# A fused decoder layer on one core: softplus steps and query mask moved to PSUM operands, one product moved to GpSimd, and all engine orders rewritten

**Profile.** How to read it: one execution, slowest core, us unless ns; L and a number is a source line. 1 busy time by engine, 2 the same in 40 slices (tenths; PEclk the granted TensorE clock), 3 DMA queues, 4 the chain that set the end, 5 groups by cost and what they waited for, 6 DMA issues and landing times.

```text
span 260.4 us, 3882 instructions
## 1 busy us (share of the span) xinstructions
PE 223.2 (86%) x1458; PEld 158.4 (61%) x1458; DVE 180.0 (69%) x153; ACT 160.3 (62%) x310; POOL 160.2 (62%) x71
## 2 busy tenths in 40 slices
PE   8999709956999967889869798899899899988992
PEld 6777404534667433348737577687667677776881
DVE  1234899999997989988989999799996250004000
ACT  4077925493858855719885869899874728154113
POOL 4004999699959999999999499999460000000000
PEclk9999976996899997599985999999999999999998
DMA  6749235962400540523314422350000000000000
GB/s 216 290 131 316 84 145 167 392 268 84 142 24 0 166 161 1 159 86 113 133 59 137 130 81 83 72 193 2 0 3 0 24 0 3 3 0 20 0 3 20
DMA packets 7269, 25.44 MB, mean 98 GB/s; under 512 B 977, under 2 KB 1746, under 8 KB 7122
## 3 DMA queue, kind: packets, MB, share of 16 engines
q1 hardware_dynamic: 7250, 25.18, 28.0%
HBM read 24.52 MB, written 0.66 MB: 97 GB/s over the span
## 4 chain that ended last, share of the span: by engine, by line
PE 33%; DVE 22%; issue 17%; POOL 14%; ACT 7%; DMA 5%; SPq 0%; DVEq 0%; POOLq 0%; ACTq 0%
PE work L760 13%; DVE state L1091 8%; POOL prod L429 7%; POOL state L1228 7%; PE work L563 4%; ACT L792 3%; DVE qmask L437 3%; DMA b_buf<-bc_scratch 2%; DVE rest L1074 2%; DMA cw_row<-cw 2%; PE work L653 2%; DVE prod L1108 2%; PE work L710 2%; PE work L686 2%; PE work L670 1%
## 5 line engine op out<-in xcount | busy, mean ns | idle before, releaser
L1228 POOL TENSOR_TENSOR state<-du,b_buf 128x1024 f32<-128x1024 f32 x32 | 82.1, 2586 | 19.7 <-DMA b_buf<-bc_scratch 19.7
L429 POOL TENSOR_TENSOR prod<-state,c_buf 128x1024 f32<-128x1024 f32 x32 | 76.4, 2407 | 12.4 <-DVE state L1091 6.0
L1091 DVE TENSOR_TENSOR_SCAN state<-decay,state 128x1024 f32<-128x1024 f32 x32 | 72.1, 2276 | 6.4 <-POOL state L1228 4.5
L897 ACT ACTIVATE decay<-delta,neg_a 128x252 f32<-128x252 f32 x128 | 52.5, 459 | 15.6 <-DVE state L1091 13.5
L653 PE MATMUL work<-prod,mat 128*128 128x512 f32 x64 | 35.0, 691 | 10.3 <-DVE mat L1032 7.8
L792 ACT ACT_TABLE_LOAD x31 | 39.8, 1283 | 1.3 <-PEq L1296 0.7
L760 PE MATMUL work<-hid_a,mat 128*128 128x256 f32 x128 | 30.3, 391 | 1.1 <-DVE hid_a L1201 0.9
L760 PE MATMUL work<-hid_b,mat 128*128 128x256 f32 x128 | 29.3, 383 | 0.0
L653 PEld LDWEIGHTS work<-prod,mat 128*128 128x128 f32 x64 | 13.5, 220 | 25.5 <-issue 12.3
L760 PEld LDWEIGHTS work<-hid_a,mat 128*128 128x128 f32 x128 | 24.8, 197 | 5.7 <-issue 1.7
L760 PEld LDWEIGHTS work<-hid_b,mat 128*128 128x128 f32 x128 | 23.9, 190 | 4.8 <-issue 1.5
(11 more groups left out here) (134 smaller groups left out, 327.6 us busy)
## 6 DMA issues: line engine op xcount, KB each, us to landing
b_buf<-bc_scratch SPq DMA_DIRECT2D x16, 512.0 KB, 4.1
c_buf<-bc_scratch SPq DMA_DIRECT2D x16, 512.0 KB, 4.0
mat<-mats SPq DMA_DIRECT2D x1, 2560.0 KB, 10.5
...
```

Of the source, the lines that this page charges most:

```text
L429: engine.tensor_tensor(products(b, n), slot(s), c_buf[c % C_RING][:, states, None, :].broadcast_to([P, SG, CH, T]), ALU.mult).then_inc(don ...
L897: i = act_(decay[:, s % DA_RING, k, c, :].rearrange("p (s t) -> p s t", t=SEQ)[:, :, 1:], delta[b % KEEP][:, c, :].rearrange("p (s t) -> p ...
L1091: vec_.tensor_tensor_scan(h, decay[:, s % DA_RING, :, :, :].rearrange("p k c t -> p (k c t)"), h, 0.0, ALU.mult, ALU.add).then_inc(scanned, 1)
L1228: nc.gpsimd.tensor_tensor(slot(s), du[b % KEEP][:, None, :, :].broadcast_to([P, SG, CH, T]), b_buf[c % B_RING][:, states, None, :].broadca ...
```

**Timings so far.**

- median of 3 runs: 263.56 us (263.06 to 264.9)
- the profiled execution's own time: 262.27 us
- its span: 260.4 us
- TensorE matmul busy: 223.2 us, 86% of the span
- VectorE busy: 180.0 us, 69%
- ScalarE busy: 160.3 us, 62%, of which 31 function-table loads 39.8 us
- GpSimd busy: 160.2 us, 62%, all before 193 us
- mean granted TensorE clock: 0.937 of full

**Task.**

```
x = LN(x + mamba(x));  x = LN(x + cross_attention(x, ctx));  x = LN(x + ffn(x))

mamba:  xc    = silu(causal depthwise conv(x_proj W_in_i))       # 256 channels
        delta = softplus(dt W_dt + b_dt)
        h_t   = exp(delta_t * A) h_(t-1) + (delta_t * xc_t) B_t  # 16 states a channel
        y_t   = sum over states of h_t C_t, + D_skip * xc_t, gated, projected
attention: 16 heads of 8; q and k normalised per head, scores squared (no softmax)
ffn:    silu gate * up (512), two 512x512 layers with exact gelu, down to 128
```

**Modification.** Four edits and new orders:

1. For blocks 1 to 3 the exponential goes into the PSUM bank "dl", over the logits, and VectorE's two rest operations read it there; the logarithm is taken in place. So the exponential waits for pre, and the logarithm waits for the two rest operations. Block 0 keeps expo in SBUF.
2. The SBUF copy q is gone. VectorE makes qmask straight from the projection in PSUM, adding the bias and multiplying by the mask in one scalar_tensor_tensor.
3. du is a step of its own, on VectorE for block 0 and on GpSimd for blocks 1 to 3, with a semaphore of its own.
4. diag and s3_centre are made by ScalarE in prep3 (three 128x128 copies with a per-partition scale).
5. ORDER is new for all five engines; the steps in them are the same but for the new du steps and VectorE's prep2, which is gone.

```diff
+DU_ON = ("dve", "pool", "pool", "pool")
...
+        def exponential(b):
+
+            return expo[:, :, :] if b == 0 else tile(("dl", b))[:, :].rearrange("p (c t) -> p c t", c=CH)
+
         def soft_end_of(eng, engine, b):
 
             wait_emptied(eng, ("dl", b))
             if b >= KEEP:
                 eng.wait_ge(scanned, STEPS * (b - KEEP + 1))
-            engine.tensor_tensor(delta[b % KEEP][:, :, :], pre[:, :, :], rest[:, :, :], ALU.add).then_inc(soft_step, 1)
-            eng.wait_ge(soft_step, 2 * b + 1)
+            engine.tensor_tensor(delta[b % KEEP][:, :, :], pre[:, :, :], rest[:, :, :], ALU.add).then_inc(delta_ready, 1)
+
+        def scan_source_of(eng, engine, b):
+
+            eng.wait_ge(delta_ready, b + 1)
             if b >= KEEP:
                 eng.wait_ge(in_ready, STEPS * (b - KEEP + 1))
-            engine.tensor_tensor(du[b % KEEP][:, :, :], delta[b % KEEP][:, :, :], xc[b % XC_KEEP][:, :, :], ALU.mult).then_inc(soft_step, 1)
-
+            engine.tensor_tensor(du[b % KEEP][:, :, :], delta[b % KEEP][:, :, :], xc[b % XC_KEEP][:, :, :], ALU.mult).then_inc(du_ready, 1)
...
             def prep3():
+                act.wait_ge(loaded["win_z"], 16)
+                wait_filled(act, ("bfm",))
+                for c in range(CH):
+                    i = act_(diag[:, c, :], ident, ACT.Copy, scale=v("d_skip")[:, c:c + 1])
+                i.then_inc(diag_ready, 1)
+                act_(s3_centre[:, :], m("centre"), ACT.Copy, scale=v("s3")[:, 0:1]).then_inc(centre_ready, 1)
...
             def soft(b):
                 exp_ln()
                 act.wait_ge(soft_act, 3 * b + 1)
-                act_(expo[:, :, :], expo[:, :, :], ACT.Exp, scale=-1.0).then_inc(soft_act, 1)
+                act.wait_ge(soft_max, b + 1)
+                e = exponential(b)
+                act_(e, expo[:, :, :], ACT.Exp, scale=-1.0).then_inc(soft_act, 1)
                 act.wait_ge(soft_act, 3 * b + 2)
-                act.wait_ge(soft_max, b + 1)
-                act_(tile(("dl", b))[:, :], expo[:, :, :].rearrange("p c t -> p (c t)"), ACT.Ln, bias=1.0).then_inc(soft_act, 1)
+                if b > 0:
+                    act.wait_ge(soft_rest, 2 * b + 2)
+                act_(tile(("dl", b))[:, :].rearrange("p (c t) -> p c t", c=CH), e, ACT.Ln, bias=1.0).then_inc(soft_act, 1)
...
             def query(b):
-                act_(q[:, :], tile(("q", b))[:, 0:T], ACT.Identity, bias=v("bq")).then_inc(q_ready, 1)
-                if b > 0:
                     wait_filled(act, ("ssq", b - 1))
-                act_(q2[:, :], tile(("q", b))[:, 0:T], ACT.Square, bias=v("bq")).then_inc(used["act"], 1)
+                act_(q2[:, :], tile(("q", b))[:, 0:T], ACT.Square, bias=v("bq")).then_inc(q_ready, 1)
...
             def soft(b):
                 if b > 0:
-                    dve.wait_ge(soft_step, 2 * b - 1)
+                    dve.wait_ge(delta_ready, b)
                 dve.wait_ge(soft_act, 3 * b + 2)
-                vec_.tensor_scalar(rest[:, :, :], expo[:, :, :], 1.0, -1.0, ALU.add, ALU.add).then_inc(soft_rest, 1)
+                e = exponential(b)
+                vec_.tensor_scalar(rest[:, :, :], e, 1.0, -1.0, ALU.add, ALU.add).then_inc(soft_rest, 1)
                 dve.wait_ge(soft_rest, 2 * b + 1)
-                vec_.tensor_tensor(rest[:, :, :], expo[:, :, :], rest[:, :, :], ALU.subtract).then_inc(soft_rest, 1)
+                vec_.tensor_tensor(rest[:, :, :], e, rest[:, :, :], ALU.subtract).then_inc(soft_rest, 1)
...
             def query(b):
+                dve.wait_ge(q_ready, b + 1)
+                if b > 0:
+                    wait_filled(dve, ("s", b - 1, HG - 1))
+                vec_.scalar_tensor_tensor(out=qmask[:, :, :], in0=tile(("q", b))[:, None, 0:T].broadcast_to([P, HI, T]), scalar=v("bq"),
+                                          in1=v("hmask")[:, :, None].broadcast_to([P, HI, T]), op0=ALU.add, op1=ALU.mult).then_inc(used["dve"], 1)
...
             def attend(b, h):
                 if h == 0:
-                    pe.wait_ge(qm_ready, b + 1)
+                    wait_emptied(pe, ("q", b))
                     pe.wait_ge(k_ready, b + 1)
```

The orders, as far as the prediction speaks of them (minus: before, plus: after). TensorE, the front, and where block 3 leaves the scan:

```diff
-        prep xm:0 prep2 bc:0 delta:0 xm:1 keys:0 xm:2 prep3 bc:1 delta:1 mamba_sum:0 mamba_sum:1 gate_m:0 bc:2
-        delta:2 mamba_sum:2 mamba_sum:3 mamba_sum:4 centre_w centre_b xm:3 key_norm:0 mamba_sum:5 mamba_sum:6
-        mamba_sum:7 gate_m:1 gate_m:2 gate_z:1 gate_z:0 gate_out:0 bc:3 delta:3 proj_out:0 mamba_sum:8 mamba_sum:9
+        prep xm:0 prep2 bc:0 delta:0 xm:1 xm:2 prep3 bc:1 delta:1 bc:2 keys:0 mamba_sum:0 mamba_sum:1 mamba_sum:2
+        centre_w delta:2 gate_m:0 mamba_sum:3 mamba_sum:4 gate_m:1 gate_z:1 gate_z:0 mamba_sum:5 mamba_sum:6
+        mamba_sum:7 centre_b xm:3 gate_m:2 gate_out:0 mamba_sum:8 bc:3 delta:3 key_norm:0 proj_out:0 mamba_sum:9
...
-        key_norm:3 norm_var:2:2 down:1 gate_out:3 norm_var:1:3 proj_out:3 norm_var:3:1 gate_up:2:0 gate_up:2:1
+        attn_out:2 norm_var:2:2 down:1 norm_var:1:3 gate_up:2:0 gate_up:2:1 gate_out:3 key_norm:3 proj_out:3
```

ScalarE, the front:

```diff
-        prep xm:0 prep2 delta:0 soft:0 decay:0 decay:1 keys:0 xm:1 xm:2 decay:2 decay:3 delta:1 prep3 soft:1 decay:4
-        decay:5 decay:6 gate_m:0 delta:2 soft:2 decay:7 centre_w decay:8 decay:9 decay:10 decay:11 xm:3 gate_m:1
+        prep xm:0 prep2 delta:0 soft:0 decay:0 decay:1 xm:1 xm:2 decay:2 decay:3 prep3 delta:1 soft:1 keys:0 decay:4
+        decay:5 centre_w decay:6 decay:7 delta:2 soft:2 decay:8 gate_m:0 gate_m:1 skip:2 gate_z:1 gate_z:0 decay:9
+        decay:10 decay:11 gate_m:2 xm:3 decay:12 decay:13 delta:3 norm_var:0:1 soft:3 decay:14 norm_scale:0:1
```

VectorE, the front, and the end of the scan:

```diff
-        prep bc:0 delta:0 soft:0 soft_end:0 scan:0 scan:1 scan:2 bc:1 scan:3 prep3 delta:1 soft:1 prep2 scan:4
-        scan:5 soft_end:1 bc:2 delta:2 soft:2 scan:6 scan:7 scan:8 scan:9 key_norm:0 soft_end:2 centre_b fold:0
+        prep bc:0 delta:0 soft:0 soft_end:0 du:0 scan:0 scan:1 prep3 scan:2 scan:3 bc:1 delta:1 soft:1 bc:2
+        soft_end:1 scan:4 scan:5 scan:6 delta:2 soft:2 scan:7 fold:0 fold:1 scan:8 scan:9 mamba_y:0 soft_end:2
+        scan:10 centre_b scan:11 gate_out:0 bc:3 scan:12 key_norm:0 delta:3 soft:3 scan:13 norm_apply:0:1 scan:14
...
-        scan:29 values:2 query:2 scan:30 scan:31 reduce:10 attend_out:2 reduce:11 mamba_y:3 norm_apply:2:2
-        key_norm:3 gate_out:3 norm_apply:1:3 norm_apply:3:1 gate_up:2:0 gate_up:2:1 values:3 query:3 attend_out:3
+        values:2 reduce:9 scan:30 scan:31 attend_out:2 reduce:10 norm_apply:2:2 reduce:11 norm_apply:1:3 mamba_y:3
+        gate_up:2:0 gate_up:2:1 gate_out:3 key_norm:3 norm_apply:3:1 query:3 values:3 attend_out:3 norm_apply:3:2
```

GpSimd, the first two blocks, and the end:

```diff
-        scan_in:0 scan_in:1 scan_in:2 scan_in:3 scan_out:0 scan_out:1 scan_in:4 scan_in:5 scan_out:2 scan_out:3
-        scan_out:4 scan_out:5 scan_in:6 scan_in:7 scan_in:8 scan_in:9 scan_out:6 scan_out:7 scan_in:10 scan_out:8
+        scan_in:0 scan_in:1 scan_in:2 scan_in:3 scan_out:0 scan_out:1 scan_out:2 scan_out:3 scan_in:4 scan_in:5
+        scan_in:6 scan_in:7 scan_out:4 scan_out:5 du:1 scan_out:6 scan_out:7 scan_in:8 scan_in:9 scan_in:10
+        scan_in:11 scan_out:8 scan_out:9 scan_in:12 scan_out:10 scan_out:11 scan_in:13 scan_in:14 scan_in:15 du:2
...
+        scan_out:22 scan_out:23 du:3 scan_in:24 scan_in:25 scan_in:26 scan_in:27 scan_out:24 scan_out:25 scan_in:28
+        scan_in:29 scan_out:26 scan_out:27 scan_in:30 scan_in:31 scan_out:28 scan_out:29 scan_out:30 scan_out:31
```

SyncE, the front:

```diff
-        prep bc_store:0 late:0 b_fetch:0 b_fetch:1 c_fetch:0 c_fetch:1 b_fetch:2 b_fetch:3 bc_store:1 c_fetch:2
-        b_fetch:4 late:1 c_fetch:3 c_fetch:4 b_fetch:5 b_fetch:6 c_fetch:5 bc_store:2 c_fetch:6 b_fetch:7 bc_store:3
+        prep late:0 bc_store:0 b_fetch:0 c_fetch:0 b_fetch:1 b_fetch:2 c_fetch:1 b_fetch:3 bc_store:1 c_fetch:2
+        late:1 b_fetch:4 c_fetch:3 c_fetch:4 b_fetch:5 bc_store:2 c_fetch:5 b_fetch:6 b_fetch:7 c_fetch:6 b_fetch:8
```

More of the change, by code:

```diff
@@ L75 @@
 LANES = {
-    "front": (("xm",), ("delta",), ("bc",), ("soft",), ("soft_end",)),
+    "front": (("xm",), ("delta",), ("bc",), ("soft",), ("soft_end",), ("du",)),
     "gates": (("gate_m",), ("gate_z",)),
@@ L117 @@
     "dve": """
-        prep bc:0 delta:0 soft:0 soft_end:0 scan:0 scan:1 scan:2 bc:1 scan:3 prep3 delta:1 soft:1 prep2 scan:4
-        scan:5 soft_end:1 bc:2 delta:2 soft:2 scan:6 scan:7 scan:8 scan:9 key_norm:0 soft_end:2 centre_b fold:0
-        scan:10 mamba_y:0 fold:1 gate_out:0 scan:11 bc:3 scan:12 delta:3 soft:3 norm_apply:0:1 scan:13 scan:14
-        query:0 values:0 scan:15 scan:16 soft_end:3 attend_out:0 scan:17 fold:2 norm_apply:0:2 mamba_y:1 scan:18
-        scan:19 gate_up:0:0 gate_up:0:1 scan:20 scan:21 key_norm:1 gate_out:1 reduce:6 norm_apply:1:1 scan:22
@@ L123 @@
-        values:1 query:1 scan:23 reduce:7 reduce:8 mamba_y:2 scan:24 key_norm:2 attend_out:1 scan:25 scan:26
-        gate_out:2 norm_apply:1:2 norm_apply:0:3 scan:27 gate_up:1:0 gate_up:1:1 reduce:9 norm_apply:2:1 scan:28
```

(24 more changed lines are left out.)

91 lines of the change are left out of this document (40 added, 51 removed).

**Estimate beforehand.** GpSimd's queue was taken to bound the scan stage, TensorE the tail. Start -0.9, idle -9.2, stretch -2.2 and du +3.6 sum to -8.7 us: 253.6 profiled, 255 as median, range 248.5 to 262.5.

**After the run.** New time over old: 0.956, so faster.

The changed kernel takes 252.49 us (median of 4 runs, 250.0 to 253.87) against 263.31 for the kernel before beside it: a ratio of 0.956, 95% interval 0.945 to 0.967. A second set of five runs gave 250.18 against 263.35: 0.9503 (0.9465 to 0.954). That is 11 to 13 us less; the forecast was 255, a gain of 8.6. Where it matters a second profile of the same kernel, of an execution of 250.76 us, stands beside it as "changed again".

A forecast was written before the change was run, and what follows sets the result against it.

The forecast's parts named there:

- what a PSUM operand does: VectorE in blocks 1 to 3: with one PSUM operand no wait for GpSimd; rest 0.72 each, mask 1.3 us.
- not what it says: Rival: the PSUM form still waits for GpSimd, rest and mask stay as long; 261.5 us, chance 0.05.
- The 4.5 of stretch: GpSimd operations beyond 2.33 us, folds apart: 2.2 us gained; by the skill's rule up to all 4.5.
- what VectorE gets back: VectorE in the scan stage: together 27 us off, net some 22 after new waits, so no bound any more.
- the idle time, by its causes: GpSimd's four gaps, from diag, softplus, centre, late sums and masks: 9.2 of 12.2 us gained, 3 kept.
- the two new waits: VectorE waits for exponential and logarithm on ScalarE: 1.7 us a block, 5.1 in three.
- the rival on the slower side: Rival: ScalarE held between exponential and logarithm, 5.78 us in two of three blocks, GpSimd runs dry; 266.5 us, chance 0.09.
- Gain 0.9: GpSimd's first scan input starts 0.9 us earlier, as the late:0 loads are issued before the store.
- edit 3 alone is a loss of 3.6 less its stretch: du of blocks 1 to 3 moved to GpSimd adds 3.6 us to the engine that sets the scan stage.
- the tail: I count nothing: From the scan stage's end to the kernel's end, TensorE's part: new orders there change the time by nothing.
- swallowed by TensorE: Rival: TensorE's work sets the end, only about 3 of 8.7 us arrives; 260.5 us, chance 0.13.
- more: Rival: no gaps remain, stretch goes whole, TensorE nearer its full clock (0.80 from 100 to 120 us); 249 us, chance 0.16.

The follow-up runs named there:

- the mended front: The changed kernel with block 0's exponential not waiting for pre and the late:0 loads behind the first three fetches; 250.33 us, 0.9503.

**Why the prediction was right, and where not.**

**Right: what a PSUM operand does.** Rest at 0.72 was priced 0.03 too high, the mask at 1.3 measured 1.28, du on GpSimd at 1.2 measured 1.26. Putting back only the SBUF form of the exponential brought back 2.71, only that of the mask 2.44 to 3.07. The rival "not what it says" falls with these lines. The rule of the Trainium skill, page SBUF — State Buffer, section Who interferes with whom, that a VectorE instruction with at most one SBUF input, outside the two-port modes, doesn't contend with GpSimd, agrees with 0.692 in all three blocks. The 4.5 of stretch didn't go whole: 2.3 to 2.5 went, and delta, the folds and the gate keep two SBUF inputs.

**Too large: what VectorE gets back.** Rest, mask, du and diag went down by 27.6 us, as summed (27). But VectorE's busy time fell from 180.0 to 160.5 only: folds, delta and gate together took 7 us more than before (the folds 11.5 for 6.6, see the end). Nor is VectorE "no bound any more": put back one edit at a time, 6.6 us of its time (the exponential) cost 4 to 6 at the end, 7.0 (diag and the centre) 5, 6.1 (du) 9 to 10 and 4.6 (the mask) 8 to 11.

**Right: the idle time, by its causes.** The mask alone took the gap of 3.42 and most of that of 3.41; diag and the centre alone took the 2.36 and part of the 3.02. In the two profiles 4.2 and 1.2 us of idle were left, 3 forecast. Of the signs named, "no GpSimd gap over 1 us" held in the second profile only; the first sum, at 36.69 and 36.80, came just before 37.

**Right: the two new waits.** What ended VectorE's idle time before the softplus's operations of the changed kernel, and, in the last line, who waited for them (us in all, times):

```profile
  ACT work L885: 2.6, 3
  ACT work L889: 2.1, 3
...
  ACT work L889: 4.8, 3
```

VectorE waited 2.6 us in three blocks for the exponential and 2.1 for the logarithm, 1.6 a block where 1.7 was said; ScalarE was held 4.8 in three, 1.6 a block. Nothing came near the 5.78 of the earlier trace rows, so the rival on the slower side falls. (L885 is the exponential, L889 the logarithm.)

**Wrong, and without effect: the start.** "Gain 0.9" was a loss of 0.4. ScalarE's timeline and the chain of waits of the changed kernel:

```profile
19.14 0.63 ACT L885 ACTIVATE expo<-expo 128x512 f32<-128x512 f32 x1 [1.00 <-DVE pre L1060]
```

```profile
1.63 5.83 DMA cw_row<-cw
```

Block 0's exponential also waits for pre, 1.00 us, though it reads SBUF and not the bank; I had counted the new waits for blocks 1 to 3 only. Besides, cw_row is 5.83 us under way, 5.37 before. That isn't the late:0 loads' doing, which are issued behind it in every run: it took 5.3 us with them early (du back on VectorE) and 5.8 with them late (the mended front). The size hardly matters: the mended front took the wait out, started 0.96 earlier and gained nothing. So the step was wrong twice, in its sign and in the belief that what GpSimd gains at the start arrives at the end.

**Wrong: "edit 3 alone is a loss of 3.6 less its stretch".** This is the main error. I took GpSimd for the sole pace of the scan stage, so that a microsecond added there cost one and one taken from VectorE counted only through gaps. du on VectorE in the new orders costs some 10 us, and moving it alone costs nothing: it adds 3.8 us of work to GpSimd and takes more than that from its idle time, which is 14.7 us with du on VectorE and 1.2 without. As an accounting of GpSimd's time the sum came out term by term, because all four edits are in it. As a list of what each edit is worth it was wrong: du is no loss (neutral alone, a gain in the new orders), diag alone brought 1.5 us for the 3 to 5 counted, and only the mask alone came out as counted (5 to 7 us, 6.5 measured). That a range built this way held is in part luck. The warning of the Trainium skill, page Perfetto Trace Analysis, section Optimizing Scalar/DVE Operations, that moving work between these two engines might not help, agrees with du alone (1.001) and not with du in the new orders (0.989 without the move, 0.950 with it).

**Wrong: "the tail: I count nothing".** It is 2.1 us shorter in both profiles, 65.4 for 67.5; with all edits in the old orders it is 67.8, so this part is the orders'. Since it is shorter, "swallowed by TensorE" falls. The second set, at 250.18, lies nearer the case "more" (249) than the forecast: its gaps did go (1.2 us left) and its stretch didn't. Its clock reason isn't borne out where it was placed (100 to 120 us was at 0.91 and at 0.83, the faster run at 0.83), though the mean clock of that run is higher, 0.962 for 0.937.

**Not settled: the spread.** 253.6 was forecast for the profiled execution; the two were 253.87 and 250.76. The 3.1 us between them arise in the scan stage, 0.9 before 117 us and 2.2 between there and 182. From 120 to 160 us the granted clock was 0.91 in the first and 1.00 in the second. No run here set the clock, so whether it is the cause stays open.
